# Top-k threshold search by sign counts of two 15-bit halves on ScalarE, and a residual that bypasses the engines, in a fused attention and expert kernel

## The diff under test

The score's 30 bits are split into two 15-bit numbers held as f32. ScalarE computes the sign of each number against the candidate, with the sum of the signs as the count; VectorE then settles a bit with one operation and prepares the next with another. After ten lead rounds there is one round a step in steps 0 to 19. The later stages move: mark 10 to 20, rank 12 to 22, place 13 to 23, spread 14 to 24, slots 15 to 25, experts from step 28 every 7 steps, the finding of their tokens 3 steps ahead in place of 4. New q and k are made every 4 steps in place of 3. Their parts are taken straight from PSUM, with the scale folded into the weight. The residual x is copied from DRAM to DRAM; the attention's bias, in three bf16 parts, is added by TensorE in the output projection.

```diff
-        BIT_STEPS = (2,) * 10
+        BIT_STEPS = (1,) * 20
-        MARK, RANK, PLACE, SPREAD, SLOT_META = 10, 12, 13, 14, 15
-        FIRST_EXPERT = 19
-        SPACING = 8
-        FIND, SCALE, TURN, GATE_UP, GATED, DOWN, SCATTER = -4, 5, 6, (7, 9), (8, 10), 11, 12
-        QK_EVERY, QK_FIRST = 3, 1
+        MARK, RANK, PLACE, SPREAD, SLOT_META = 20, 22, 23, 24, 25
+        FIRST_EXPERT = 28
+        SPACING = 7
+        FIND, SCALE, TURN, GATE_UP, GATED, DOWN, SCATTER = -3, 5, 6, (7, 9), (8, 10), 11, 12
+        QK_EVERY, QK_FIRST = 4, 1
...
-            def store_acc(i):
-                tiles = slice(CT * i, CT * i + CT)
-                sp.wait_ge(x_bias_up, 1)
-                sp.dma_start(acc.rearrange("(t p) e -> p t e", p=P)[:, tiles], x_bias[:, tiles]).then_inc(acc_out, 16)
+            def copy_residual(i):
+                rows = slice(CT * P * i, CT * P * (i + 1))
+                sp.dma_start(acc[rows], x.rearrange("b s e -> (b s) e")[rows]).then_inc(acc_out, 16)
...
             pool.wait_ge(bias_up, 1)
-            for c in range(CHUNKS):
-                pool.wait_ge(x_in[c], 16)
-            pool.tensor_tensor(x_bias[:], x_nat[:], bias_row[:].unsqueeze(1).broadcast_to([P, TILES, E]),
-                               ALU.add).then_inc(x_bias_up, 1)
+            pool.tensor_copy(bias_parts[:, 0], same).then_inc(bias_step, 1)
...
+            pool.tensor_tensor(bias_rows[:], bias_mix[:], bias_rest[:], ALU.add).then_inc(bias_rows_up, 1)
...
+            def first_part(n, q_ps, k_ps):
                 if n >= 2:
                     act.wait_ge(parts_out[n % 2], 16 * PARTS * (n // 2))
-                act.activation(qk_parts[:, n % 2, :, 0], qk_f[:, n % 2], ACT.Copy).then_inc(part0_up, 1)
+                act.activation(qk_parts[:, n % 2, 0, 0], q_ps, ACT.Identity, bias=bq_scaled[:]).then_inc(part0_up, 1)
+                act.activation(qk_parts[:, n % 2, 1, 0], k_ps, ACT.Identity, bias=bqk_sb[:, 1:2]).then_inc(part0_up, 1)
...
+            def compare(k):
+                half, r = divmod(k, HALF_BITS)
+                act.wait_ge(search, k + 1)
+                if r == 0:
+                    act.wait_ge(key_up, half + 1)
+                unit = 2.0 ** (HALF_BITS - 1 - max(r - 1, 0) - HALF_BITS * half)
+                with nc.allow_low_precision(reason="a sum of 128 signs is a whole number up to 128"):
+                    act.activation(sides[:], (high, order_key)[half][:], ACT.Sign, bias=cand[:], scale=1.0 / unit,
+                                   accum_out=count[:]).then_inc(counted, 1)
...
-            take_misc(("m0", 0))
+            for k in range(LEAD_BITS):
+                compare(k)
+                if k == HALF_STEPS - 1:
+                    take_misc(("m0", 0))
             for n in range(B):
                 for s in range(STEPS):
+                    for k in bits_at(n, s)[:1]:
+                        compare(k)
                     exp_unit(n, s)
...
-            def try_bit(k):
-                dve.wait_ge(search, k + 1)
-                dve.tensor_scalar(cmp[:], scoresT[:], cand[:].bitcast(F32), 0.0, ALU.is_ge, ALU.add,
-                                  accum_out=count[:]).then_inc(counted, 1)
-                if k + 1 < BITS:
-                    dve.tensor_tensor(cand_next[:], cand[:], bits_i[:, k + 1:k + 2],
-                                      ALU.bitwise_or).then_inc(next_up, 1)
+            def split_scores():
+                dve.wait_ge(scT_ps, 1)
+                bits = misc_ps[:, 0:P].bitcast(I32)
+                dve.tensor_scalar(high_int[:], bits, HALF_BITS, None, ALU.logical_shift_right).then_inc(key_step, 1)
+                dve.tensor_scalar(low_int[:], bits, (1 << HALF_BITS) - 1, None, ALU.bitwise_and).then_inc(key_step, 1)
+                dve.wait_ge(key_step, 1)
+                dve.tensor_copy(high[:], high_int[:]).then_inc(key_up, 1)
...
             def settle_bit(k):
+                half, r = divmod(k, HALF_BITS)
                 dve.wait_ge(count_ps, k + 1)
-                dve.scalar_tensor_tensor(out=reject[:], in0=ff_ps[1][:, 0:1], scalar=CAP - 0.5,
-                                         in1=bits_f[:, k:k + 1], op0=ALU.is_lt, op1=ALU.mult).then_inc(rejected, 1)
...
-                dve.tensor_tensor(cand[:], base[:], reject[:], ALU.bitwise_xor).then_inc(search, 1)
+                dve.wait_ge(half_up, 2 + k)
+                out = cand if r < HALF_BITS - 1 else (high_limit, low_limit)[half]
+                step = search if out is not high_limit else high_up
+                dve.scalar_tensor_tensor(out=out[:], in0=ff_ps[1][:, 0:1], scalar=2.0 * CAP - TOKENS - 1,
+                                         in1=cand_half[:], op0=ALU.is_lt, op1=ALU.add).then_inc(step, 1)
+                if r < HALF_BITS - 1:
+                    dve.wait_ge(search, k + 2)
+                    dve.tensor_scalar(cand_half[:], cand[:], 2.0, -0.5, ALU.mult, ALU.add).then_inc(half_up, 1)
...
                 for u in range(2):
-                    ins = pe.matmul(misc_ps[:, u * E:(u + 1) * E], o_normT[:, u * P:(u + 1) * P], wp_sb[:],
-                                    start=True, stop=True)
+                    pe.matmul(misc_ps[:, u * E:(u + 1) * E], o_normT[:, u * P:(u + 1) * P], wp_sb[:],
+                              start=True, stop=False)
+                    ins = pe.matmul(misc_ps[:, u * E:(u + 1) * E], ones_row[:], bias_rows[:], start=False, stop=True)
```

More of the change, by code:

```diff
@@ L15 @@
 HEADS = 16
[L16 to L17 removed]
+HALF_BITS = 15
 def attention_moe_block(nc, x, w_qk, b_qk, w_v, b_v, w_p, b_p, w_gate, w1, w3, w2, out):
@@ L119, in attention_moe_block @@
         scores = sb("scores", [P, TILES, NE])
-        scoresT = sb("scoresT", [P, P])
-        cmp = sb("cmp", [P, P])
-        count = sb("count", [P, 1], BF16)
-        cand = sb("cand", [P, 1], I32)
-        cand_next = sb("cand_next", [P, 1], I32)
-        reject = sb("reject", [P, 1], I32)
+        high_int = sb("high_int", [P, P], I32)
+        low_int = sb("low_int", [P, P], I32)
+        high = sb("high", [P, P])
+        low = sb("low", [P, P])
+        order_key = sb("order_key", [P, P])
+        sides = sb("sides", [P, P], BF16)
+        count = sb("count", [P, 1], BF16)
+        cand = sb("cand", [P, 1])
+        cand_half = sb("cand_half", [P, 1])
+        high_limit = sb("high_limit", [P, 1])
+        low_limit = sb("low_limit", [P, 1])
+        limit = sb("limit", [P, 1])
         above = sb("above", [P, P])
@@ L211, in attention_moe_block @@
         parts_out = [sem("parts_out0"), sem("parts_out1")]
-        x_bias_up = sem("x_bias_up")
+        bias_step = sem("bias_step")
+        bias_rows_up = sem("bias_rows_up")
         acc_out = sem("acc_out")
         gate_step = sem("gate_step")
-        bits_up = sem("bits_up")
+        key_step = sem("key_step")
+        high_up = sem("high_up")
+        key_up = sem("key_up")
         gate_exp = sem("gate_exp")
@@ L269, in attention_moe_block @@
         STEPS = 12
-        BITS = TOP_BIT + 1
+        BITS = 2 * HALF_BITS
         LEAD = 11
@@ L497, in _ @@
                                pattern=[[1, P]], channel_multiplier=-1).then_inc(pool_ready, 1)
+            same = bias_row[0:PARTS]
             pool.wait_ge(bias_up, 1)
-            for c in range(CHUNKS):
-                pool.wait_ge(x_in[c], 16)
-            pool.tensor_tensor(x_bias[:], x_nat[:], bias_row[:].unsqueeze(1).broadcast_to([P, TILES, E]),
-                               ALU.add).then_inc(x_bias_up, 1)
+            pool.tensor_copy(bias_parts[:, 0], same).then_inc(bias_step, 1)
+            pool.wait_ge(bias_step, 1)
+            pool.tensor_tensor(bias_rest[:], same, bias_parts[:, 0], ALU.subtract).then_inc(bias_step, 1)
+            pool.wait_ge(bias_step, 2)
+            pool.tensor_copy(bias_parts[:, 1], bias_rest[:]).then_inc(bias_step, 1)
+            pool.wait_ge(bias_step, 3)
+            pool.tensor_tensor(bias_parts[:, 2], bias_rest[:], bias_parts[:, 1], ALU.subtract).then_inc(bias_step, 1)
+            pool.tensor_scalar(bias_mix[:], bias_parts[:, 0], ident[0:PARTS, 0:1], None,
+                               ALU.mult).then_inc(bias_step, 1)
+            pool.wait_ge(bias_step, 5)
+            pool.tensor_scalar(bias_rest[:], bias_parts[:, 1], ident[0:PARTS, 1:2], None,
+                               ALU.mult).then_inc(bias_step, 1)
+            pool.wait_ge(bias_step, 6)
+            pool.tensor_tensor(bias_mix[:], bias_mix[:], bias_rest[:], ALU.add).then_inc(bias_step, 1)
+            pool.wait_ge(bias_step, 7)
+            pool.tensor_scalar(bias_rest[:], bias_parts[:, 2], ident[0:PARTS, 2:3], None,
+                               ALU.mult).then_inc(bias_step, 1)
+            pool.wait_ge(bias_step, 8)
+            pool.tensor_tensor(bias_rows[:], bias_mix[:], bias_rest[:], ALU.add).then_inc(bias_rows_up, 1)
             def gather(e, s):
@@ L551, in take_xT @@
                 act.activation(xnT[:, c * CHUNK:(c + 1) * CHUNK], nat_ps[c % 2][:], ACT.Copy).then_inc(xT_up, 1)
```

(97 more changed lines are left out.)

88 lines of the change are left out of this document (31 added, 57 removed).

## The computation

```python
def attn(x, W1, b1, Wp, bp):            # 16 heads of 8, x is (8, 256, 128)
    h = x @ W1 + b1                      # split into q, k, v per head
    w = einsum('bhqd,bhkd->bhqk', q, k) / sqrt(d)
    w = softmax(w * mask - (1 - mask) * 1e6)     # causal
    return merge(w @ v) @ Wp + bp
def ffn(x, wg, w1, w3, w2):             # 2048 tokens, 8 experts, capacity 512
    scores = softmax(xt @ wg)
    top_scores, sel = top_k(scores.T, 512)       # each expert picks 512 tokens
    routed = xt[sel] * top_scores
    h = silu(routed @ w1) * (routed @ w3)        # hidden 256
    return zeros.at[sel].add(h @ w2)
xn = layernorm(x)
out = x + attn(xn, ...) + ffn(xn, ...)
```

## Where the time went without the edit

| | before |
|---|---|
| time, median of 3 (lowest to highest) | 263.74 us (263.01 to 264.94) |
| the profiled execution: time / span | 263.11 us / 261.3 us |
| PE busy | 193.5 us (74%) |
| PE weight loads busy | 137.4 us (53%) |
| DVE busy | 176.1 us (67%) |
| ACT busy | 116.5 us (45%) |
| POOL busy | 109.2 us (42%) |
| granted TensorE clock, mean | 0.831 |

### Profiler output for the unedited kernel

How to read it: one execution, slowest core, us unless ns; L and a number is a source line. 1 busy time by engine, 2 the same in 40 slices (tenths; PEclk the granted TensorE clock), 3 DMA queues, 4 the chain that set the end, 5 groups by cost and what they waited for, 6 DMA issues and landing times.

```text
span 261.3 us, 5054 instructions
## 1 busy us (share of the span) xinstructions
PE 193.5 (74%) x1835; PEld 137.4 (53%) x1835; DVE 176.1 (67%) x528; ACT 116.5 (45%) x224; POOL 109.2 (42%) x103
## 2 busy tenths in 40 slices
PE   0587144558568559869899897998999969999940
PEld 0376122435356346556667566575675844776620
DVE  4696899875863896786757867576678484845113
ACT  7561000152443734735555553545455544555810
POOL 5625600010101140751483874848538487260800
PEclk9995555555555957999999999997999988999995
DMA  6023442033376230551454644636446273040357
GB/s 193 20 60 122 124 132 90 1 103 87 110 213 177 87 112 20 155 156 28 110 99 125 134 98 114 106 100 119 91 122 127 49 157 72 13 43 6 30 140 194
DMA packets 32029, 26.38 MB, mean 101 GB/s; under 512 B 3428, under 2 KB 29188, under 8 KB 32004
## 3 DMA queue, kind: packets, MB, share of 16 engines
q1 hardware_dynamic: 25940, 21.53, 27.8%
q0 software_dynamic: 5632, 4.33, 12.3%
q10 hardware_dynamic: 432, 0.20, 0.3%
HBM read 17.24 MB, written 8.45 MB: 98 GB/s over the span
## 4 chain that ended last, share of the span: by engine, by line
PE 32%; DVE 13%; DMA 4%; issue 4%; POOL 3%; ACT 1%; POOLq 1%; DVEq 0%; SPq 0%; ACTq 0%
PE gate_ps L1252 6%; PE gate_ps L1261 5%; PE up_ps L1254 4%; DVE row_m L856 3%; PE pv_ps L1206 3%; POOL expert_sum L525 3%; DMA expert_sum<-y_sb,tok_index 2%; DMA sums<-expert_sum 2%; DVE tok_local L955 2%; PE up_ps L1236 2%; DVE xg_scaled L966 2%; DVE before L951 2%; PE misc_ps L1080 1%; PE nat_ps L1160 1%; PE misc_ps L1271 1%
## 5 line engine op out<-in xcount | busy, mean ns | idle before, releaser
L856 DVE TENSOR_REDUCE row_m<-nat_ps 128x2 f32<-128x512 f32 (+1 forms) x96 | 64.4, 684 | 21.6 <-PE nat_ps L1167 16.1
L654 ACT ACTIVATE probs<-tr_ps 128x512 f32<-128x512 f32 x96 | 55.7, 595 | 40.9 <-PE tr_ps L1185 21.9
L525 POOL DMA_INDIRECT expert_sum<-y_sb,tok_index x32 | 51.1, 1598 | 47.9 <-ACT y_sb L646 40.5
L486 POOL TENSOR_TENSOR qk_parts_sb<-qk_rest,qk_parts_sb 128x512 bf16<-128x512 f32 x7 | 8.4, 1207 | 67.4 <-ACT qk_parts_sb L572 67.4
L513 POOL DMA_INDIRECT xg<-token_table,tok_index x32 | 31.6, 987 | 11.9 <-issue 9.0
L984 DVE SCALAR_TENSOR_TENSOR silu<-tanh_g,gate_ps 128x512 f32<-128x512 f32 x16 | 11.0, 686 | 22.7 <-ACT tanh_g L669 22.7
L1167 PE MATMUL nat_ps<-k_aug,q_aug 128*128 128x128 bf16 x128 | 24.7, 244 | 0.0
L1165 PE MATMUL nat_ps<-k_aug,q_aug 72*128 72x128 bf16 x128 | 24.3, 241 | 0.3 <-DVE row_m L856 0.3
L1183 PE MATMUL tr_ps<-q_aug,k_aug 128*128 128x128 bf16 x128 | 23.5, 236 | 1.3 <-ACT probs L654 1.1
L1185 PE MATMUL tr_ps<-q_aug,k_aug 75*128 75x128 bf16 x128 | 23.6, 236 | 0.0
L1206 PE MATMUL pv_ps<-probs,v_aug 128*32 128x256 f32 x256 | 22.7, 429 | 0.4 <-ACT probs L654 0.2
(11 more groups left out here) (180 smaller groups left out, 396.2 us busy)
## 6 DMA issues: line engine op xcount, KB each, us to landing
q_aug<-qk_parts SPq DMA_DIRECT2D x48, 96.0 KB
k_aug<-qk_parts SPq DMA_DIRECT2D x48, 96.0 KB
qk_parts<-qk_parts_sb SPq DMA_DIRECT2D x24, 128.0 KB, 1.9
w_sb<-w SPq DMA_DIRECT2D x24, 128.0 KB
token_table<-xn SPq DMA_DIRECT2D x4, 272.0 KB, 2.6
x_nat<-x SPq DMA_DIRECT2D x4, 256.0 KB, 3.8
expert_sum<-x_bias SPq DMA_DIRECT2D x4, 256.0 KB, 2.6
xg<-token_table,tok_index POOLq DMA_INDIRECT x32
```

Of the source, the lines that this page charges most:

```text
L525: pool.indirect_dma_start(out=acc[:, :], out_offset=bass.IndirectOffsetOnAxis(ap=tok_index[:, e, s:s + 1], axis=0), in_=y_sb[:, e % 2, s, ...
L654: act.activation(probs[:, s % 6, :], tr_ps[s % 2][:], ACT.Exp).then_inc(exp_up, 1)
L856: dve.tensor_reduce(dst, nat_ps[v % 2][:].rearrange("p (h k) -> p h k", h=heads), AX_X, ALU.max).then_inc(nat_max, 1)
```

## Timing with the edit

The edit saved 3.0% of the run time.

The kernel after takes 256.19 us (median of four, 254.20 to 257.90) against 264.23 us before: a ratio of 0.970 with a 95% interval of 0.960 to 0.980, or 8.0 us less. The profiled execution took 257.73 us, with a span of 256.0 us; PE was busy 202.4 us, DVE 160.3, ACT 125.9 and POOL 108.7. Executions more than 1.5% above the fastest of the same kernel, which every kernel can have, are left out of the ratios.

A forecast was written before the change was run, and what follows sets the result against it. The prediction took the kernel's end to hang on the last expert's output, with some 20 us after it. It summed 263.7 - 3 - 1 - 3 - 7.5 = 249.2 us and said 248.5 us, with 240 to 257.

The forecast's parts named there:

- The end hangs on the last expert's output, and 20 us follow it: Tail: after the last expert's output, some 20 us of scatter, load back and store follow, and these stay.
- The front: 3 us less from the bias's POOL operation, 1 us from the lead: Ahead of the search: POOL operation gone frees 3.9 us, score split adds 0.9, net 3 less; ten lead rounds 1 less.
- The split of the scores: Ahead of the search: splitting the scores into two halves adds about 0.9 us to the path.
- 28 steps ahead of the experts at 2.0 us each, 56 us, 3 us less than the 19 steps of before: Steps 0 to 27: one round a step hides behind the units; 56 us against 59 for the 19 steps before.
- From the first expert to the last output: 8.5 us less, less 1 us for the bias's matmuls: Expert stretch: 60 steps for 67, at 1.1 to 1.3 us of PE each; 8.5 us less, bias matmuls take back 1.
- The strongest way to the other side, 28 steps at 2.6 us: Steps 0 to 27: low clock and round-trip waits make 73 us, experts save only 3; 271 us; chance of slower 0.07.

## Review

### Why the prediction was right or wrong

The time of 256.2 us lies in the predicted range of 240 to 257, at its upper edge, and the direction was right; the gain of 8.0 us was about half of the 15 us forecast.

The main cause of the measured gain is the denser packing of the experts: one every 7 steps in place of 8. The end hangs on the last expert's output. It comes in step 88 now, in step 86 before, and with the new start and experts every 8 steps it would come in step 95. With the new schedule alone in the kernel before, the time was 255.16 us, 8.4 less; with the same schedule and experts every 8 steps it was 262.30 us, a ratio of 0.996 to the kernel before (0.988 to 1.004). So 7.1 of the 8.4 us are the spacing. All else in the schedule (one round a step for two, marks and experts nine steps later) brings and costs nothing that can be measured: the later start is made up for, as 28 steps with one round of the search each took 63.8 us there, where 19 had taken 59.0, and the stretch behind them 128.6 us in place of 135.7. What the spacing would bring without the later start was not run.

- **The end hangs on the last expert's output, and 20 us follow it.** Right: 20.9 us after, 20.5 before.
- **The front: 3 us less from the bias's POOL operation, 1 us from the lead.** Right in kind and near in size. With that operation alone taken from the kernel before the time was 3.0 us less, and the scores' operation on VectorE took 0.29 in place of 4.21 us. In the traces step 0 came 4.8 us earlier. Two of the terms inside were off. The split of the scores, put at 0.9 us more, cost nothing: from the end of the scores' operation to the first compare it was 2.0 us before and 1.75 after. And a round in the lead became 0.35 us shorter (1.32 to 0.97 from compare to compare), though it crosses one more engine, while the lead as a whole, from the first compare to step 0, went from 14.2 to 13.6 us only: one compare came 3.9 us behind the one before it, as VectorE first split the maxima and ScalarE copied them and issued a DMA (1.34 us). The Trainium skill, "GPSIMD Engine Reference", section Specifications, says that GpSimd shares its SBUF interfaces with VectorE, with contention for VectorE instructions that have two SBUF inputs; the scores' product is such an instruction, and this case's traces agree, at 3.9 us.
- **28 steps ahead of the experts at 2.0 us each, 56 us, 3 us less than the 19 steps of before.** This is the step that failed. They took 68.5 us, 2.45 us each, which is 9.5 us more than the 19 steps and not 3 less. The prediction had one round a step hide behind the units. Without the 15 rounds of the low half, steps 0 to 19 took 37.9 in place of 49.2 us, and the whole kernel 243.95 in place of 256.19, so a round costs 0.7 to 0.8 us and does not hide. Part of that can be TensorE's clock: 30 of 104 counted matmuls of those steps ran at its lower level without the rounds, and 58 of 104 with them. TensorE's program order puts each count between two units, and it waited 12.2 us for the sum of the signs, in 12 of the 20 steps. With the compares back on VectorE the kernel took 262.3 us, so taking them off ScalarE, with one operation more in each round, makes the steps dearer and not cheaper. The eight steps of marking and ranking, priced at 2.0 us as well, took 19.3 us, 2.4 each; TensorE stood 4.1 us of them in one wait for a chain on VectorE. No run changed that part.
- **From the first expert to the last output: 8.5 us less, less 1 us for the bias's matmuls.** Right in direction, and the packing measured 7.1 us by itself, near the 8.5. The reason given, 1.1 to 1.3 us of TensorE's work for each step left out, was right in part only. In the traces the stretch was 10.4 us shorter (125.3 against 135.7), and TensorE's busy time fell by 2.8 us of that (121.9 to 119.1). The other 7.6 us are idle time: its waits for VectorE's scaling of the experts' tokens alone fell from 9.6 to 2.8 us. With the schedule alone they were 3.2 us, and with it and experts every 8 steps 4.7, so most of this part comes with the rest of the schedule and not with the spacing.
- **The strongest way to the other side, 28 steps at 2.6 us.** It named the right place: the round trip of three engines did add waits, to 2.45 us a step. What it joined to it, experts that lose most of their gain in waits for gathers, did not come: TensorE's waits there became shorter.

Added up by the traces: 4.8 less at the front, 9.5 more ahead of the experts, 10.4 less behind, 0.4 more in the tail, or 5.3 us for the profiled executions (261.3 to 256.0); the medians differ by 8.0.

What the new schedule alone (255.16 us) and the bias's removal alone (3.0 us less) would give together is 252.2 us by sum, and the whole change takes 256.2. So the rest of it, the compare on ScalarE with two halves, the parts straight from PSUM and the bias through TensorE, costs about 4.0 us. This is a difference of runs that takes the two gains to add up; no run had the two together, or that part alone. Its place in the traces is steps 0 to 19, 49.2 against 44.9 us, and the stretch behind step 28, 125.3 against 121.7 us. The compare put back on VectorE does not give it back (262.3 us). With the subtraction of the first parts of q and k one step later, as in the kernel before, the time was 254.97 us, inside the scatter of 254.2 to 257.9. So which piece costs it is open, and part of it can be TensorE's clock, at its lower level in 58 of 104 counted matmuls of steps 0 to 19 against 40 of 108 with the schedule alone.

### What to carry to other kernels

When a chain ends with the last of several equal jobs, count what in-order work stands ahead of that job's end: the last output in step 88 in place of 95 was worth 7.1 us here, with no instruction made faster. A serial search that is woven into another program is priced by leaving half of its rounds out, not by the busy time of its instructions: a round that took 0.97 us from compare to compare in the lead cost 0.7 to 0.8 us of the kernel's time in the steps, though the busiest engine was busy 75% there. And before an operation is moved from a busy engine to an idler one, look at who waits: with the schedule alone VectorE was busy 78% in steps 0 to 19, and the kernel that took the compare off it, with other changes beside, was busy 56% on VectorE and needed 49.2 us for them in place of 44.9.

### What the runs showed of the hardware

The first 20 us of the same program differ between executions by TensorE's clock, and that shifts all that follows. The kernel after and its variant without the low half are the same up to the lead. In the first, then in the second, the logits of two chunks on TensorE:

```profile
15.84 3.58 PE L1100 MATMUL gate_ps<-wg_sb,xnT 128*128 128x8 f32 x16
```

```profile
15.07 1.95 PE L1100 MATMUL gate_ps<-wg_sb,xnT 128*128 128x8 f32 x16
```

In the first all such matmuls start at the interval of the lower level up to the scores, in the second they go over to the shorter one at about 14 us. The scores come at 26.3 and at 22.3 us. I take this for much of the spread of the kernel after (254.2 to 257.9 us), of which the profile shows one of the longer executions; the others have no trace.

The granted clock of a window can be wrong. In the profile of the kernel after it stands at 1.00 from 0 to 55 us, but the rows of that stretch show matmuls at 1.2 GHz, and from about 54 us at 2.4:

```profile
44.89 0.32 PE L1190 MATMUL nat_ps<-k_aug,q_aug 72*128 72x128 bf16 x1
44.99 0.31 PE L1192 MATMUL nat_ps<-k_aug,q_aug 128*128 128x128 bf16 x1
...
54.39 0.22 PE L1190 MATMUL nat_ps<-k_aug,q_aug 72*128 72x128 bf16 x1
54.45 0.22 PE L1192 MATMUL nat_ps<-k_aug,q_aug 128*128 128x128 bf16 x1
```

The starts are 0.10 to 0.11 us apart in the first pair and 0.06 in the second. So the mean clocks of 0.831 before and 0.913 after say nothing of a better clock, and neither does the 0.80 of the window from 41.87 us. The Trainium skill, "TensorE: Matmul & The Clock Gate", section Wait — 56ns, not 53.3ns?, gives 106.7 ns and 55.6 ns from start to start for 128 columns at the two levels; the rows agree. Its section Seeing it yourself warns that the clock events of a trace have been seen to be unreliable, as they are in this one.
